# Copying the transposed probabilities of two units with one instruction on ACT and one on DVE

### Which function is being tuned?

```python
def _L0_xcond_ref(x, cond, context, ...):     # 16 heads of 64, with rope
    attn_in = _adaln(x, cond, ln1_w, ln1_b, g1_w, g1_b, b1_w, b1_b)
    x = _attn(attn_in, attn_in, sa_wq, sa_wkv, sa_wo, sa_bo) + x
    cross_in = _adaln(x, cond, ln1_w, ln1_b, g1_w, g1_b, b1_w, b1_b)
    x = _attn(cross_in, _ln(context, ca_lnc_w, ca_lnc_b), ca_wq, ca_wkv, ca_wo, ca_bo) + x
    ...
# _attn: the core of it, for each head
sim = jnp.einsum('bhnd,bhmd->bhnm', q, k) * DH ** (-0.5)
a = jax.nn.softmax(sim, axis=-1)
o = jnp.einsum('bhnm,bhmd->bhnd', a, v)
def _L1_xcond_ref(...):                       # the same shape, 16 heads of 16, no rope
```

### What was edited?

The two banks of ps_t become one tensor of two adjoining banks, and the four probT buffers become two of double size, each for a pair. ACT and DVE skip step T of even units, and at the place of the odd unit copy 1,024 columns, raising the semaphores by 2. PE waits ahead of the transposes of an even unit for the copy of the whole pair before, and not at all for the copies ahead of an odd unit; ahead of AV it always waits for the copy of the whole pair.

```diff
-        probT = [sb(f"probT{k}", [P, 2, 512], F16) for k in range(4)]
+        probT = [sb(f"probT{k}", [P, 2, 2, 512], F16) for k in (0, 1)]
...
-        ps_t = [bank("ps_t0"), bank("ps_t1")]
+        ps_t = ctx.enter_context(nc.psum_tensor("ps_t", [P, 2, 512], F32))
...
                     elif what == "T":        # ACT
+                        if j % 2 == 0:
+                            continue
                         act.wait_ge(pt_ready, t.u + (j + 1))
-                        act.wait_ge(av_done, t.u + ((j | 1) - 3))
-                        a.activation(probT[j % 4][0:st.KP, HI, :], ps_t[j % 2][0:st.KP, :], ACT.Copy,
-                                     scale=P_SCALE).then_inc(pt_hi, 1)
+                        act.wait_ge(av_done, t.u + (j - 3))
+                        a.activation(probT[j // 2 % 2][0:st.KP, HI, :, :], ps_t[0:st.KP, :, :], ACT.Copy,
+                                     scale=P_SCALE).then_inc(pt_hi, 2)
...
                     elif what == "T":        # DVE
+                        if j % 2 == 0:
+                            continue
                         dve.wait_ge(pt_hi, t.u + (j + 1))
-                        dst = probT[j % 4][0:st.KP]
-                        v.scalar_tensor_tensor(dst[:, LO], ps_t[j % 2][0:st.KP, :], P_SCALE, dst[:, HI],
-                                               ALU.mult, ALU.subtract).then_inc(pt_copied, 1)
+                        dst = probT[j // 2 % 2][0:st.KP]
+                        v.scalar_tensor_tensor(dst[:, LO], ps_t[0:st.KP, :, :], P_SCALE, dst[:, HI],
+                                               ALU.mult, ALU.subtract).then_inc(pt_copied, 2)
...
                     elif what == "T":        # PE
                         pe.wait_ge(p_ready, t.u + (j + 1))
-                        pe.wait_ge(pt_copied, t.u + (j - 1))
+                        if j % 2 == 0:
+                            pe.wait_ge(pt_copied, t.u + j)
                         for blk in range(4):
-                            last = te.transpose(ps_t[j % 2][0:st.KP, blk * P:(blk + 1) * P],
+                            last = te.transpose(ps_t[0:st.KP, j % 2, blk * P:(blk + 1) * P],
                                                 prob[j % 2][:, blk * st.KP:(blk + 1) * st.KP], ident[:, :])
...
                     elif what == "AV":       # PE
-                        pe.wait_ge(pt_copied, t.u + (j | 1 if st.split else j) + 1)
+                        pe.wait_ge(pt_copied, t.u + ((j | 1) + 1))
```

More of the change, by code:

```diff
@@ L1106, in run @@
                     if what == "M1":
-                        modulation(0, ps_t[1])
+                        modulation(0, ps_t[:, 1, :])
                     elif what == "MOD":
@@ L1231, in pair_tiles @@
                         for name in names for m in (0, 1)]
-            modulate(ps_t[1], pair_tiles("g1_w", "b1_w"))
+            modulate(ps_t[:, 1, :], pair_tiles("g1_w", "b1_w"))
             pe.wait_ge(ident_step, 7)
@@ L1371, in run @@
                                         last = te.matmul(ps_o[n % 2][:, pos * w:(pos + 1) * w],
-                                                         probT[unit % 4][0:st.KP, pp, blk * P:(blk + 1) * P],
+                                                         probT[unit // 2 % 2][0:st.KP, pp, unit % 2, blk * P:(blk + 1) * P],
                                                          vview(t)[0:st.KP, vp, kt, m * st.TH + h, :],
```

### What did one profiled run look like?

One profiled execution on the slowest core, in us unless ns is written; L12 is line 12 of the kernel. 1 busy time (PEld: TensorE's weight loads), 2 busy tenths in 40 slices (PEclk: granted clock), 3 DMA queues, 4 the chain that ended last, 5 costly groups with the idle time before them and its releaser, 6 DMA issues.

```text
span 1434.4 us, 37535 instructions
## 1 busy us (share of the span) xinstructions
PE 1260.8 (88%) x13760; PEld 1025.8 (72%) x13760; DVE 1082.9 (75%) x2376; ACT 854.6 (60%) x2133; POOL 538.7 (38%) x550
## 2 busy tenths in 40 slices
PE   4899999899999879988989878988889877888887
PEld 4677778687876657766767766767777666777776
DVE  4999999788987777676677667688788676666663
ACT  2456555455665465553554466687777686767663
POOL 2655545344445454543544421211111122323223
PEclk9999999999999999999999999999999988999999
DMA  6104110000001111000000000010000120000000
GB/s 232 38 16 62 46 31 2 17 17 19 2 19 28 56 31 32 2 19 20 1 16 16 1 16 9 29 48 17 16 15 18 34 68 2 19 19 17 8 9 23
DMA packets 42795, 39.02 MB, mean 27 GB/s; under 512 B 14545, under 2 KB 40209, under 8 KB 42641
## 3 DMA queue, kind: packets, MB, share of 16 engines
q1 hardware_dynamic: 33328, 22.54, 5.4%
q10 hardware_dynamic: 9312, 14.36, 3.7%
HBM read 28.41 MB, written 8.47 MB: 26 GB/s over the span
## 4 chain that ended last, share of the span: by engine, by line
PE 63%; DVE 15%; issue 11%; ACT 6%; POOL 3%; DMA 1%; ACTq 1%; DVEq 0%; SPq 0%; POOLq 0%
PE ps_j L1240 18%; PE ps_s L1341 13%; PE ps_j L1408 12%; PE ps_t L1350 10%; PE ps_o L1371 5%; DVE negmax L1175 3%; ACT prob L973 3%; DVE probT L1181 2%; DVE sh L1149 2%; PE ps_j L1380 2%; PE ps_j L1270 1%; DVE wsplit L1014 1%; DVE xhat_A L1069 1%; DVE t L1147 1%; POOL vaug L776 1%
## 5 line engine op out<-in xcount | busy, mean ns | idle before, releaser
L973 ACT ACTIVATE prob<-ps_s,negmax 128x256 f32<-128x256 f32 (+1 forms) x1024 | 340.8, 434 | 10.2 <-DVE negmax L1175 9.3
L979 ACT ACTIVATE probT<-ps_t 128x512 f16<-128x512 f32 (+1 forms) x384 | 221.6, 597 | 182.9 <-PE ps_t L1350 180.2
L1175 DVE TENSOR_REDUCE negmax<-ps_s 128x2 f32<-128x512 f32 (+1 forms) x384 | 243.8, 672 | 90.1 <-PE ps_s L1341 89.6
L1350 PE MATMUL ps_t<-ident,prob 128*128 128x128 f32 (+1 forms) x1536 | 236.2, 289 | 28.3 <-ACT prob L973 24.1
L1181 DVE SCALAR_TENSOR_TENSOR probT<-ps_t,probT 128x512 f16<-128x512 f32 (+1 forms) x384 | 255.4, 681 | 3.7 <-ACT probT L979 3.1
L808 POOL TENSOR_TENSOR sh<-sh,ropesb 128x512 f32<-128x512 f32 (+1 forms) x128 | 152.2, 1189 | 270.4 <-DVE sh L1149 267.7
L1341 PE MATMUL ps_s<-kbd,qT 64*128 64x120 f32 (+1 forms) x2048 | 248.0, 362 | 2.8 <-ACT prob L973 2.7
L1350 PEld LDWEIGHTS ps_t<-ident,prob 128*128 128x128 f32 (+1 forms) x1536 | 174.5, 145 | 82.3 <-issue 47.2
L1341 PEld LDWEIGHTS ps_s<-kbd,qT 64*128 64x128 f32 x2048 | 176.0, 202 | 48.1 <-issue 37.1
L1240 PE MATMUL ps_j<-hT_A,wsplit 128*128 128x256 f16 x1440 | 182.2, 278 | 23.3 <-DVE hT_A L1113 8.6
L1371 PE MATMUL ps_o<-vaug,probT 128*128 128x65 f16 (+3 forms) x4608 | 176.3, 183 | 0.4 <-DVE probT L1181 0.4
(11 more groups left out here) (125 smaller groups left out, 1707.8 us busy)
## 6 DMA issues: line engine op xcount, KB each, us to landing
x_after_sa<-yt SPq DMA_DIRECT2D x16, 256.0 KB, 2.1
xt<-x_after_sa SPq DMA_DIRECT2D x16, 256.0 KB, 2.6
wload<-in_L_xcond_sa_wkv ACTq DMA_DIRECT2D x4, 512.0 KB, 5.1
x_after_ff<-xb_F SPq DMA_DIRECT2D x8, 256.0 KB, 2.1
xt<-x_after_ff SPq DMA_DIRECT2D x8, 256.0 KB, 2.6
out<-xb_F SPq DMA_DIRECT2D x8, 256.0 KB, 2.2
xt<-in_x SPq DMA_DIRECT2D x6, 256.0 KB, 2.7
ctxt<-in_ctx SPq DMA_DIRECT2D x16, 90.0 KB, 2.5
```

The costliest lines, as they stand in the source:

```text
L973: last = a.activation(prob[j % 2][:, c], ps_s[j % 2][:, c], ACT.Exp, bias=negmax[j % 2][:, hh:hh + 1])
L979: a.activation(probT[j % 4][0:st.KP, HI, :], ps_t[j % 2][0:st.KP, :], ACT.Copy, scale=P_SCALE).then_inc(pt_hi, 1)
L1175: v.tensor_reduce(negmax[j % 2][:, 0:st.HU], ps_s[j % 2][:, 0:st.HU * st.NK].rearrange("p (h n) -> p h n", h=st.HU), AX_X, ALU.max, negate ...
L1350: last = te.transpose(ps_t[j % 2][0:st.KP, blk * P:(blk + 1) * P], prob[j % 2][:, blk * st.KP:(blk + 1) * st.KP], ident[:, :])
```

### How fast was the old version?

| what | value |
|---|---|
| median of 3 runs | 1436.03 us (1435.8 to 1438.05) |
| the profiled execution, own time | 1436.1 us |
| its span | 1434.4 us |
| PE, DVE, ACT busy in the span | 1260.8, 1082.9, 854.6 us |
| PE busy from 50 to 350 us | 289.59 of 300 us |
| PE busy from 650 to 1000 us | 306.07 of 350 us |
| DVE busy in these two stretches | 272.58 and 245.91 us |
| mean granted TensorE clock | 0.954 |
| share of DVE's probT copy (L1181) in the chain of waits | 2% |
| share of PE, DVE, ACT in that chain | 63%, 15%, 6% |

### What was expected?

TensorE was taken as the limit at first (50 to 350 us), but idle 174 us over the run, much of it ended by DVE. Terms of -3 -2 +2 = -3 us gave 1433 us, range 1423 to 1446.

### Did it help?

The edit cost 7.5% of the run time.

The kernel with the change takes 1544.8 us (median of 4 runs, 1540.4 to 1546.3) against 1436.15 us before: ratio 1.0748, 95% interval 1.0721 to 1.0776. It is 109 us slower, far outside the forecast range.

A forecast was written before the change was run, and what follows sets the result against it.

The forecast's parts named there:

- The next pair's first transposes also wait for the whole copy, though they come some microseconds later: PE, before a pair's first transposes: waiting for both banks' copy, together with ACT's later copy, costs 2 us in all.
- 0.4 us longer in front of the next exponentials: Fourth stage, ACT: both halves copied after the next pair's scores, delaying exponentials 0.4 us; within the 2 us counter-term.
- The savings: ACT and DVE copies: 0.18 and 0.15 us saved a pair, 35 and 29 us in all, mostly off the path.
- The way to the slower side: Later pairs: coarser hand-over delays awaited exponentials, 0.4 us on 30 pairs, ending at 1445 us; slower by over 0.2%: 0.30.

### Why was the prediction wrong?

**The main cause.** In the fourth stage, the self-attention of the second block, PE does the first transposes of a pair, then the scores of the next pair, then the second transposes. With the copies by unit, the two PSUM banks were two buffers: the first was copied by ACT under the scores, and PE could refill it while DVE still copied the second. With copies by pair the two banks are one buffer. ACT's copy (1.02 us) begins after the second transposes, DVE's (1.23 us) after ACT's, the next pair's first transposes after DVE's, and the next scores after those: 3.70 us from second to first transposes in place of 2.08 us in the pairs looked at, 3.51 in place of 2.42 us in the median of the stage. In 62 of the stage's 63 passages from one pair to the next DVE's copy was the last thing to end, 0.15 us ahead of the transposes in the median. Seven of the stage's eight turns (one turn is one sequence, eight pairs) grew from 235.4 to 317.1 us, 82 of the 109 us; with that stage alone put back to copies by unit the kernel took 1459.5 us in place of 1544.8.

**What each part costs.** With PE's wait for the whole pair alone, and all copies as before, the kernel took 1487.2 us, 50 us more than before. With ACT's one copy, DVE's in halves and each bank waited for by itself it took 1505.4 us, 68 us more. With DVE's one copy on top of the pair wait, and ACT's in halves, it took 1489.8 us, no different from the wait alone. In each of these three the fourth stage also ran at a lower granted clock (0.88 to 0.91 in place of 0.99), so a part of each cost is the clock's.

**"The next pair's first transposes also wait for the whole copy, though they come some microseconds later": this step failed.** The forecast gave it, with the later copy on ACT, 2 us in all. In the fourth stage of the kernel before, the wait had no room: in one pair the transposes started at 1099.52 us, about 0.2 us after the copy of their bank (the first of two that took 1.28 us together from 1098.65), beside the other bank's copy, which was still running at that moment in 53 of 63 passages. The trace showed only 4.2 us of waits on the copy because in 44 of 63 passages the exponentials came last, often by a hair, not because there was slack. Read as slack, a small wait hid a second chain of nearly the same length. The whole-pair wait made that chain longer by 0.6 us (the other bank's copy), and that alone cost 50 us; the joined copies then put ACT's whole turn and DVE's whole turn behind the second transposes.

**"0.4 us longer in front of the next exponentials": right in size for one pair, wrong in how many pairs pay it.** With ACT's copy whole and PE at the full clock the exponentials start 1.66 us after the second transposes in place of 1.19 us, so 0.47 us later. The forecast charged a few pairs for it, 30 at worst. But in the fourth stage the exponentials already stood close to the transposes in the kernel before (in the median PE started 0.40 us after them), and the late copy also holds back DVE's copy, and so the release of the bank. With ACT's copy whole and DVE's in halves both ended together, 0.14 and 0.15 us ahead of the transposes, and that stage was 42 us longer; how much of this goes to the exponentials and how much to the bank is not shown. In the first stage, where both transposes are adjacent, the late copy costs less: 11 to 15 us up to the eighth store in the four kernels with ACT's copy whole there, and none in the two with it in halves.

**The clock was not in the sum.** The forecast counted the wait only. With waits of up to 2.5 us in front of the transposes of a pair PE was granted 0.86 of its clock in that stage in place of 0.99, a mix of 2.4 and 1.2 GHz, and since PE's scores and transposes are links of the loop, the lower clock makes the loop longer. With 512 transposes of no use put into the idle time the granted clock was 0.99 again and the kernel took 1519.6 us, 25 us less than without them. I see no other way in which added work could shorten the loop, and none shows in these runs, so I put the clock's part at 25 us or more; that is an argument from one run, not a separate measurement of the clock. The Trainium skill, TensorE: Matmul & The Clock Gate, HAM oscillation, describes a related pattern: waits for DMA in each round, after which every round starts at the lower clock. This trace agrees in part: the waits here are for ACT and DVE, and only some rounds ran slow, 23 of 63 groups of eight score matmuls with over 1.5 us in place of 1.13 us.

**The savings** were forecast well for one instruction, and overrated in sum. 1,024 columns took 1.02 us on ACT and 1.22 us on DVE, forecast 1.01 and 1.21. But two copies back to back took 1.08 and 1.28 us before, not twice the 0.60 and 0.68 of one, so such a pair saved 0.06 us. The busy time of these copies fell by 25 us on ACT (221.6 to 196.6) and 22 us on DVE (255.4 to 233.5), forecast 35 and 29; the busy time of the whole engines fell by only 17 and 6 us. Neither engine was the limit in the fourth stage: DVE was busy 200 of 257 us.

**The way to the slower side** was named, coarser hand-over, but priced at 9 us above the time before, from 30 pairs at 0.4 us less the 3 us of gain. In the fourth stage it was 82 us over the 56 pairs of seven turns, about 1.5 us at each, the lower clock included.

The Trainium skill, Perfetto Trace Analysis, Optimizing Scalar/DVE Operations, says that grouping into larger operations helps if the engine is saturated, and that where Scalar or Vector are not saturated but cause bubbles elsewhere, breaking instructions up may let work finish sooner. This case agrees: ACT was busy 60% of the span and DVE 75% in the kernel before, and joining their copies, with the wait that goes with it, cost 109 us.

Left open: from the eighth to the ninth store, mostly the cross-attention and feed-forward of the first block, the kernel with the fourth stage by unit was 9 us shorter than before (457.8 against 466.7), and others were up to 8 us longer. That part was not taken apart, nor were the 4 to 10 us at the end. With the fourth stage put back the kernel was still 22 us slower than before, and some 14 of these lie ahead of the eighth store, so in the first stage. The wait of the value product for the whole pair was never tried by itself; PE waited 2.1 us in all there.

### What carries over to other kernels?

Before joining two copies out of two PSUM banks, write down what each bank waits for and what waits for it: one instruction over both turns two buffers into one, and the producer, both copies and the next producer step then stand in a row. A small wait in the profile is not proof of slack; compare the end of each of the releasers with the start of what they release. A delay of 0.4 us costs that much in every turn of a loop that has no room at that place. And where TensorE is a link of a loop that has grown idle, add the price of the lower clock.

### What was unexpected in the hardware?

- Work that does nothing made the kernel faster: 512 transposes of 128 columns, 1.07 us for each eight, lowered the time from 1544.8 to 1519.6 us, with a granted clock of 0.99 in place of 0.86 in that stage.
- Two like instructions back to back on PSUM take less than twice one: 1.28 us for two of 0.68 us on DVE, 1.08 us for two on ACT. The mean of one instruction overrates what joining them saves.
